# Two row blocks' stores ahead of a load on SyncE, between the feed-forward layer and attention

### What is the reference?

```python
x = x + _L0_xattn_ref(_layernorm(x), ctx, ...)       # quantised product with the context
x = x + _L0_ffn_ref(_layernorm(x), W, b, A, B, ...)  # feed-forward with routed low-rank part
x = x + _L1_xattn_ref(_layernorm(x), ctx, ctx, mask, wq, wk, wv, wo, 0)  # 32 query heads, 8 key heads, rotary
x = x + _L1_ffn_ref(_layernorm(x), W_up, gate_w, ...)
```

### Which lines change?

In SyncE's program, the stores of hT blocks 4 and 5, with that of x2's block 6 between them, stand before the wait for the x2 stores, the load of hT's quarter 2 and the loads of two query weights. They stood after these.

```diff
         load_h(0, 3)
         store_x2(4)
         store_x2(5)
+        store_h(4)
+        store_x2(6)
+        store_h(5)
 
         e.wait_ge(v_h.sem, v_h["h", 5])
         for i in (4, 5):
             e.wait_ge(d_x[i].sem, d_x[i]["store"])
         load_h(0, 2)
         for n in range(4, 6):
             load_w(("q", n))
-        store_h(4)
-        store_x2(6)
-        store_h(5)
```

### What did one profiled run look like?

How to read it: one execution, slowest core, us unless ns; L and a number is a source line. 1 busy time by engine, 2 the same in 40 slices (tenths; PEclk the granted TensorE clock), 3 DMA queues, 4 the chain that set the end, 5 groups by cost and what they waited for, 6 DMA issues and landing times.

```text
span 2128.0 us, 25620 instructions
## 1 busy us (share of the span) xinstructions
PE 2050.4 (96%) x9172; PEld 1535.6 (72%) x9176; DVE 1619.1 (76%) x2903; ACT 985.7 (46%) x1402; POOL 704.4 (33%) x481
## 2 busy tenths in 40 slices
PE   8999999999779999999999999999999999998899
PEld 6777786877657777777777776677777777776687
DVE  5987797657468888788888888788787788788543
ACT  3232321222255555555555555455565555556210
POOL 1332232411133433434343433333434343433300
PEclk9999999999899999999999999999999999999899
DMA  7442543321788787887777899878777786877521
GB/s 274 154 157 88 200 139 120 110 99 52 270 209 166 153 171 145 177 169 153 168 166 158 181 246 212 190 165 171 152 169 171 149 188 137 183 145 159 163 80 50
DMA packets 654878, 340.84 MB, mean 160 GB/s; under 512 B 574720, under 2 KB 591360, under 8 KB 652704
## 3 DMA queue, kind: packets, MB, share of 16 engines
q1 hardware_dynamic: 654752, 339.21, 66.2%
HBM read 152.50 MB, written 44.04 MB: 92 GB/s over the span
## 4 chain that ended last, share of the span: by engine, by line
PE 85%; DVE 6%; DMA 4%; issue 2%; SPq 2%; ACT 1%; POOL 1%; DVEq 0%; ACTq 0%
PE ps L43 28%; PE ps L45 27%; PE ps L44 27%; PE ps L802 1%; SPq L615 1%; DMA araw<-in_wq 1%; DVE pp L1478 1%; DMA pT<-pp 1%; DVE psb L1461 1%; DVE t_sb L1129 1%; PE ps L809 0%; DMA x_scratch<-x_hi 0%; POOL u_sb L1896 0%; DMA raw<-in_ctxT 0%; DMA h_scratch<-khl 0%
## 5 line engine op out<-in xcount | busy, mean ns | idle before, releaser
L1784 ACT ACTIVATE psb<-psb,st 128x1024 f32<-128x1024 f32 x256 | 295.1, 1153 | 236.7 <-DVE st L1464 236.7
L1478 DVE SCALAR_TENSOR_TENSOR pp<-psb,st,pp 128x1024 f16<-128x1024 f32 x256 | 392.9, 1535 | 4.5 <-ACT pp L1791 2.4
L1461 DVE CUSTOM_DVE_ANT_0 psb<-ps,mask 128x1024 f32<-128x1024 f32 x256 | 313.3, 1224 | 102.2 <-PE ps L45 92.1
L1791 ACT ACTIVATE pp<-psb,st 128x1024 f16<-128x1024 f32 x256 | 293.8, 1148 | 143.3 <-DVE st L1473 140.2
L1920 POOL TENSOR_TENSOR wol<-araw,woh 128x512 fp32r<-128x512 f32 x128 | 168.3, 1315 | 450.4 <-ACT woh L1743 450.4
L1920 POOL TENSOR_TENSOR wql<-araw,wqh 128x512 fp32r<-128x512 f32 x128 | 165.1, 1290 | 354.2 <-ACT wqh L1743 354.2
L1129 DVE TENSOR_TENSOR x_lo<-ps,x_lo 128x512 f32<-128x512 f32 x264 | 181.0, 686 | 54.2 <-PE ps L45 54.0
L43 PE MATMUL ps<-woh,osb 128*128 128x512 f32 x512 | 202.7, 396 | 8.7 <-DVE x_lo L1129 3.8
L43 PE MATMUL ps<-ksb,qsb 128*128 128x512 f32 x512 | 200.9, 392 | 10.4 <-DVE st L1461 10.4
L43 PE MATMUL ps<-pT,vsb 128*128 128x512 f16 x512 | 196.2, 383 | 9.1 <-DMA pT<-pp 9.1
L45 PE MATMUL ps<-woh,osb 128*128 128x512 f32 x512 | 200.4, 391 | 0.0
(11 more groups left out here) (255 smaller groups left out, 4106.0 us busy)
## 6 DMA issues: line engine op xcount, KB each, us to landing
araw<-in_wq SPq DMA_DIRECT2D x128, 256.0 KB, 4.7
araw<-in_wo SPq DMA_DIRECT2D x128, 256.0 KB, 4.4
k_scratch<-khl SPq DMA_DIRECT2D x32, 512.0 KB, 3.6
ksb<-k_scratch SPq DMA_DIRECT2D x16, 1024.0 KB, 6.1
raw<-in_wv SPq DMA_DIRECT2D x16, 512.0 KB, 4.6
raw<-in_ctxT SPq DMA_DIRECT2D x16, 512.0 KB, 4.3
raw<-in_wk SPq DMA_DIRECT2D x16, 512.0 KB, 5.7
raw<-in_ctx SPq DMA_DIRECT2D x16, 512.0 KB, 4.9
```

Source lines behind the costliest of these rows:

```text
L1461: e.tensor_tensor_reduce(out=psb[:, n % 3, :], in0=pair(n % 2 * 2), in1=mask[:, i, :], scale=1.0, scalar=LOWEST, op0=ALU.add, op1=ALU.max, ...
L1478: e.scalar_tensor_tensor(out=pp[:, r, 1024:2048], in0=psb[:, r, :], scalar=st[:, n // 4 % 4, 16 + i:17 + i], in1=pp[:, r, 0:1024], op0=ALU ...
L1784: e.activation(P, P, ACT.Exp, bias=c[:, 4 + i:5 + i], accum_out=c[:, 8 + i:9 + i]).then_inc(a_exp.sem, 1)
L1791: e.activation(pp[:, r, 0:1024], psb[:, r, :], ACT.Copy, scale=st[:, n // 4 % 4, 16 + i:17 + i]).then_inc(a_ph.sem, 1)
```

### How fast was the old version?

| | |
|---|---|
| time, median of 3 runs | 2127.74 us (2124.68 to 2130.53) |
| profiled execution | 2129.77 us, span 2128.0 us |
| PE (TensorE matmul) busy | 2050.4 us, 96% |
| DVE (VectorE) / ACT (ScalarE) / POOL (GpSimd) busy | 76% / 46% / 33% |
| chain that ended last, by engine | PE 85%, DVE 6%, DMA 4%, issue 2%, SPq 2% |
| bytes moved on the queue of SyncE | 339.21 MB, 66.2% of 16 engines' span |

### What was expected?

The prediction took a chain of transfers through SyncE's order, not TensorE, to set the end: transposes 7 us earlier, part lost to hT's later third quarter, some 5 us remaining, hence 2122.5 us, range 2117 to 2128.

### Faster or slower?

New time over old: 0.9971, so close to no change.

The kernel takes 2121.52 us with the change (median of 17 runs, 2117.33 to 2124.89) against 2127.74 us before (17 runs, 2124.68 to 2132.5): 6.22 us less, a ratio of 0.9971 with a 95% interval of 0.9964 to 0.9977. The profiled execution's span is 2121.7 us, against 2128.0 before. The edit reorders SyncE's program alone.

What follows compares the result with a forecast made beforehand.

Steps and rivals of the forecast that it cites:

- this chain: Around the change, transfers in SyncE's order, not TensorE, set the end; TensorE idles 12.35 us before row block 6's transposes.
- The likeliest case: Whole kernel: the gain falls short of 0.3% (6.4 us), so the time stays within 0.3%; chance 0.61.
- The start of the transposes: Row block 6: block 4's store lands about 556, so transposes start near 557.5 us rather than 564.63, 7 us earlier.
- What was to be lost again: First query product: hT's third quarter goes out near 558, lands at 565 to 566; rotation near 569, some 5 us remain.
- The 6.1 us that the forecast took for a load alone: Block 4's store: basis for estimating 3 to 4 us more for its 1 MB, landing at about 556.
- The carrying on: After the first rotation: masks, first softmax and attention loop move forward with the some 5 us that remain.
- The slower side: SyncE's shared queue: third quarter, rotation tables and keys land late, first products start later; about 2135 us, chance 0.06.
- The forecast's 0.23 us a product: First query product, second half: 12 matmuls at about 0.23 us each after hT's third quarter lands.

### Why was the prediction right?

**The main cause.** Block 4's store had stood behind two things that it did not need: SyncE's wait until two x2 stores had landed, and 1.5 MB of loads. Everything that followed, up to the first rotation of a query, hung on its landing through a staging tile that holds one block. Moving that one store alone gave 2120.02 us against 2128.37 before; the whole change gave 2121.52 against 2127.74, and the two gains do not differ within the runs' intervals. The prediction named this chain, and it holds.

**The time.** 2122.5 us was forecast, 2121.52 measured, inside the range of 2117 to 2128. The likeliest case was put just within 0.3%. The ratio of 0.9971 is a gain of 0.29%, right at that bound, with an interval of 0.23% to 0.36% that lies on both sides. That the time came within 1 us is in part luck: the first rotation was forecast some 5 us earlier and came 7.26 us earlier, and about 1 us of that, which the forecast's sum did not have, was lost again behind it.

**The start of the transposes.** Forecast 557.5 us, measured 556.87. The store was taken to land near 556, some 3 to 4 us behind the x2 stores; it landed at 555.49, 2.45 us behind them, and ScalarE's copy of the second half started at 555.50. TensorE's idle went from 12.35 to 4.47 us.

**How much each obstacle cost.** The prediction did not split them. With the store left behind the wait but put ahead of the loads, it landed in 4.14 us instead of 8.10, and the transposes came 6.24 us earlier of the 7.88 us that the whole change gave. So most of the delay was the loads in front, and the rest the wait, in which the transfers ran dry (2 GB/s from 552 to 554 us). That kernel took 2124.16 us.

**What was to be lost again.** The forecast had hT's third quarter land at 565 to 566 us and the rotation start near 569, for some 5 us in all. It landed at 563.53 (557.34 + 6.19), TensorE waited 1.32 us for it, and the rotation started at 566.68. That term was mis-sized: the load was taken to queue for the length of the 1 MB store in front, 7 to 8 us from issue to landing, but its 6.19 us is no more than the 6.7 us that the same load took before, on a queue that had run dry. The store's halves had gone out at 555.67 and 556.84 and landed 2.6 and 3.3 us later, near 558.3 and 560.1, so only a part of it still stood in front when the load went out at 557.34. Where the whole of a 1 MB store was issued less than 1 us ahead of the load (block 4's store behind the wait but ahead of the loads), the load took 8.0 us. The 6.1 us that the forecast took for a load alone is a median over loads in the attention loop; no run shows that those ran alone.

**Where the gain stopped growing.** With block 4's store put even ahead of the x2 stores, the transposes came 2.93 us earlier still. TensorE then waited 4.03 us for the third quarter, whose load waits for the x2 stores; the product that needs it started only 1.84 us earlier, and after that wait TensorE worked at a granted clock of 0.50, so that twelve products took 5.32 us instead of 3.02. The rotation came 0.46 us later. That kernel took 2123.84 us, a ratio of 0.9981 (0.9972 to 0.999), which overlaps that of the whole change (0.9964 to 0.9977). So two things bound this order: the arrival of the third quarter, which the prediction named, and the clock that falls while TensorE waits for it, which it did not.

**Moving block 5's store as well** brings nothing that can be measured. With block 4's store moved alone and block 5's left behind the loads, the third quarter was early and TensorE had no wait for it; but the store landed in 8.63 us behind the loads, block 6's copies waited for it, and VectorE, whose program puts them first, rotated at the same moment (28.94 and 28.95 us after a common event). The prediction counted the third quarter's delay as the price of the change without seeing that block 5's store would collect the same price from the other side.

**The carrying on.** It was forecast that the masks and the loop move forward with the rotation. Of its 7.26 us, 6.62 were left at the second masked maximum, the mask's landing having been waited for 6.38 instead of 5.74 us, and 6.3 at the end of the profiled executions (2128.0 and 2121.7 us).

**The slower side.** It was that the third quarter, the rotation tables and the keys would land so late behind two stores that the first products start later than before. They did not: of these only the third quarter was waited for, 1.32 us, and the first rotation came 7.26 us earlier. Every transfer of this stretch is issued by SyncE on one queue. The Trainium skill, in "DMA: Bandwidth & Descriptors", section "Queues, rings and completion order", says that each DMA engine takes descriptors in the order of its ring. The traces agree: the second half of one and the same store took 4.14 us with only its first half ahead of it on the queue, 8.10 us behind 1.5 MB of loads and 10.62 us behind two x2 stores and the loads ahead of them.

### What carries over to other kernels?

When a tile has one buffer, the store that frees it belongs in the issue order at the moment its data is ready: look for a wait or a bulk load that stands ahead of it in program order and does not feed it. The length of an idle stretch is not the gain: list what else must arrive before the next step (here a quarter of hT, and the copy of the following block) and take the last of them, and look at the clock at which TensorE works after the wait that is left. A hole in the transfers next to idle engines, here 2 GB/s for 2 us, can mark a place where the issue order waits for something that the queue could have worked past.

### What did the runs show of the hardware?

- After an idle of 4.47 us TensorE worked at the 1.2 GHz level: with the change the granted clock was 0.50 from 558 to 560 us and 0.88 from 560 to 562. Before, after 12.35 us, it was 0.50 too. Where the store stood ahead of the x2 stores, the transposes after an idle of 1.54 us ran at full speed (1.09 us for the eight, against 1.83 with the change), but the later idle of 4.03 us brought the clock to 0.50: twelve products then took from 562.44 to 567.76 us, 5.32 us, where the same twelve took 3.02 with the change (563.66 to 566.68). That is 2.3 us on top of a wait of 4 us. The forecast's 0.23 us a product held with the change, but not here.
- A store's wait in the queue was not lost time while the queue was moving. Block 4's store took 10.62 us to land with the change, longer than the 8.10 of before, and still landed 7.8 us earlier.
